# Causal attention: masks written into PSUM by ScalarE instead of added by TensorE, and first-pass scores packed into 36 full banks

**Trace summary.** How to read it: one execution, slowest core, us unless ns; L and a number is a source line. 1 busy time by engine, 2 the same in 40 slices (tenths; PEclk the granted TensorE clock), 3 DMA queues, 4 the chain that set the end, 5 groups by cost and what they waited for, 6 DMA issues and landing times. The chain is left out here.

```text
span 5008.5 us, 125957 instructions
## 1 busy us (share of the span) xinstructions
PE 4584.8 (92%) x51324; PEld 2718.1 (54%) x51324; DVE 3760.3 (75%) x5802; ACT 3480.4 (69%) x5475; POOL 2201.4 (44%) x1271
## 2 busy tenths in 40 slices
PE   6999999969999999999999599789999999999997
PEld 2433444336666666666666234356666666666664
DVE  4877777357888888888887287278888888888884
ACT  1766666537878888887887146378888787888884
POOL 1111010036656565665655010066566565656551
PEclk6999999779999999999999679689999999999998
DMA  4221120000000000000000130000000000000000
GB/s 80 42 42 34 28 41 3 2 32 10 10 7 19 2 24 2 15 10 16 10 6 2 37 52 3 32 10 10 2 15 10 15 10 15 10 2 24 2 6 9
DMA packets 70047, 87.97 MB, mean 18 GB/s; under 512 B 22532, under 2 KB 44288, under 8 KB 68864
## 3 DMA queue, kind: packets, MB, share of 16 engines
q1 hardware_dynamic: 67720, 76.41, 6.6%
q10 hardware_dynamic: 1728, 3.15, 0.4%
HBM read 65.11 MB, written 13.63 MB: 16 GB/s over the span
## 5 line engine op out<-in xcount | busy, mean ns | idle before, releaser
L1097 PE MATMUL ps<-l_wqk,l_xa 128*128 128x512 f32 x1536 | 773.2, 627 | 42.4 <-DVE l_rs L1563 42.0
L691 DVE TENSOR_REDUCE a_pm<-ps 128x1 f32<-128x512 f32 (+3 forms) x912 | 566.7, 658 | 207.0 <-PE ps L585 203.4
L1207 PE MATMUL ps<-l_yb,l_mh 128*128 128x256 f32 x3072 | 710.2, 381 | 2.1 <-issue 2.1
L789 ACT ACTIVATE a_pt<-ps 128x512 f32<-128x512 f32 x864 | 482.5, 600 | 322.0 <-PE ps L591 316.5
L1520 POOL TENSOR_TENSOR l_pn<-l_pe,l_rl 128x1024 f32<-128x1024 f32 x192 | 365.2, 1902 | 558.2 <-DVE l_rl L1601 558.1
L1207 PEld LDWEIGHTS ps<-l_yb,l_mh 128*128 128x128 f32 x3072 | 564.3, 190 | 74.6 <-issue 5.5
L1563 DVE TENSOR_TENSOR l_rs<-ps,l_tab 128x512 f32<-128x512 f32 x768 | 491.0, 681 | 0.0
L1097 PEld LDWEIGHTS ps<-l_wqk,l_xa 128*128 128x128 f32 x1536 | 276.7, 194 | 378.3 <-issue 297.1
L1511 POOL TENSOR_TENSOR l_qkn<-l_rc,l_rn 128x1024 f32<-128x1024 f32 x192 | 386.4, 2013 | 202.9 <-DVE l_rn L1581 202.9
L1503 POOL TENSOR_TENSOR l_rc<-l_rc,l_rs 128x1024 f32<-128x1024 f32 x192 | 451.9, 2354 | 44.6 <-DVE l_rs L1563 44.6
L1571 DVE TENSOR_REDUCE l_ss<-l_sq 128x16 f32<-128x1024 f32 x384 | 464.8, 1211 | 2.8
(11 more groups left out here) (225 smaller groups left out, 9134.9 us busy)
## 6 DMA issues: line engine op xcount, KB each, us to landing
l_wqk<-in_lWqkv SPq DMA_DIRECT2D x24, 512.0 KB, 4.4
scratch<-a_parts SPq DMA_DIRECT2D x12, 768.0 KB, 4.8
a_qs<-scratch SPq DMA_DIRECT2D x72, 128.0 KB
a_ks<-scratch SPq DMA_DIRECT2D x60, 128.0 KB
l_wvt<-in_lWvT SPq DMA_DIRECT2D x12, 512.0 KB, 5.2
l_wo<-in_lWo SPq DMA_DIRECT2D x12, 512.0 KB, 6.7
l_w<-in_lW SPq DMA_DIRECT2D x12, 341.0 KB, 2.9
scratch<-b_parts SPq DMA_DIRECT2D x4, 768.0 KB, 4.9
```

Source lines behind the costliest of these rows:

```text
L691: nc.vector.tensor_reduce(to, src, AX.X, ALU.max).then_inc(s1_free, 1)
L789: nc.scalar.activation(pt[:, K % 3, n - GROUPS[k][0], :], ps[:, 3 + N2 % 3, :], ACT.Exp).then_inc(s2_free, 1)
L1097: last = nc.tensor.matmul(ps[:, x, :], xa[:, u, o:o + P], wqk[:, a * INNER + x * CH:a * INNER + (x + 1) * CH], start=True, stop=True)
L1207: last = nc.tensor.matmul(ps[:, 6, 0:2 * P], mh[:, h, :], yb[:, n % 2, h, :], start=h == 0, stop=h == LH - 1, skip_group_check=True)
```

**Timings so far.**

| what | before |
|---|---|
| time, median of 3 (lowest to highest) | 5014.56 us (4994.25 to 5019.52) |
| span of the profiled execution | 5008.5 us |
| TensorE busy, whole span | 4584.8 us (92%) |
| VectorE busy, whole span | 3760.3 us (75%) |
| ScalarE busy, whole span | 3480.4 us (69%) |
| causal stage a, about 60 to 1000 us | TensorE 882, VectorE 670, ScalarE 556 us busy |

**Reference program.**

```python
scores = jnp.einsum('bhqd,bhkd->bhqk', q, k) * jnp.sqrt(jnp.float32(hd))
causal = jnp.triu(jnp.ones((Lp, Lp), dtype=bool), k=1)
scores = jnp.where(causal, -jnp.inf, scores)
m = jnp.max(scores, axis=-1, keepdims=True)
e = jnp.exp(scores - m)
e = jnp.where(causal, 0.0, e)
w = e / (jnp.sum(e, axis=-1, keepdims=True) + 1e-06)
out = jnp.einsum('bhqk,bhkd->bhqd', w, v)
```

**Modification.** For a diagonal item ScalarE copies the mask (bf16 in SBUF) to the bank as soon as the bank is free, and TensorE adds the scores to it without a mask product. TensorE waits for that copy (masked1, masked) instead of for the free bank. The second pass's mask is written right after the exponential that frees the bank; the first pass's is written three items ahead, after a wait for VectorE's reduction. The first pass's items that were not full (384 columns wide, or 256 and 128 wide in groups) are packed so that a quad has 28 off-diagonal and 8 diagonal items, all of 512 columns; the maxima of each piece go to one of five slots. The second pass's groups are put in another order. The final reduction of the maxima of a quad becomes two instructions.

```diff
@@ -55,27 +55,27 @@
 def first_items():
 
     single = [[(j, qt, 0, CH, False, 0)] for qt in (4, 5, 6, 7) for j in range(4)]
-    single += [[(j, 7, CH, 384, False, 0)] for j in range(4)] + [[(j, 3, 0, 384, False, 0)] for j in range(4)]
-    several = [[(j, 6, CH, 256, False, 256 * (j % 2)) for j in two] for two in ((0, 1), (2, 3))]
-    several += [[(j, 2, 0, 256, False, 256 * (j % 2)) for j in two] for two in ((0, 1), (2, 3))]
-    several += [[(j, 5, CH, P, False, P * j) for j in range(4)], [(j, 1, 0, P, False, P * j) for j in range(4)]]
+    packed = [[(j, 5, CH, P, False, 0), (j, 7, CH, 384, False, P)] for j in range(4)]
+    packed += [[(j, 2, 0, 256, False, 0), (j, 6, CH, 256, False, 256)] for j in range(4)]
+    packed += [[(j, 1, 0, P, False, 0), (j, 3, 0, 384, False, P)] for j in range(4)]
     diag = [[(j, qt, qt * P, P, True, P * j) for j in range(4)] for qt in range(QT)]
+    off = [single.pop(0) if n % 7 in (0, 1, 3, 5) else packed.pop(0) for n in range(28)]
     out = []
-    for n in range(8):
-        out += single[3 * n:3 * n + 3] + diag[n:n + 1]
-    for n, item in enumerate(several):
-        out.insert(6 * n + 5, item)
+    for n in range(QT):
+        out += off[7 * n // 2:7 * (n + 1) // 2] + diag[n:n + 1]
     return out
 
 
 def second_items():
 
     diag = [[(j, kt, kt * P, P, True, P * j) for j in range(4)] for kt in range(QT)]
-    groups = [diag[0:4],
-              [[(j, 0, P, 384, False, 0), (j, 2, 3 * P, P, False, 384)] for j in range(4)],
+    full = [[[(j, kt, CH, CH, False, 0)] for j in range(4)] for kt in range(4)]
+    groups = [[[(j, 0, P, 384, False, 0), (j, 2, 3 * P, P, False, 384)] for j in range(4)],
+              diag[0:4],
               [[(j, 1, 2 * P, 256, False, 256 * (j % 2)) for j in two] for two in ((0, 1), (2, 3))],
+              full[0],
               diag[4:8],
-              *([[(j, kt, CH, CH, False, 0)] for j in range(4)] for kt in range(4)),
+              *full[1:],
               [[(j, 4, 5 * P, 384, False, 0), (j, 6, 7 * P, P, False, 384)] for j in range(4)],
               [[(j, 5, 6 * P, 256, False, 256 * (j % 2)) for j in two] for two in ((0, 1), (2, 3))]]
     items, spans = [], []
@@ -103,6 +103,14 @@
 
 HALVES = half_groups()
 GROUP_OF = [k for k, (lo, hi) in enumerate(GROUPS) for _ in range(lo, hi)]
+SLOTS = 5
+
+
+def max_slot(j, qt, slot):
+
+    return SLOTS * (16 * (qt % 2) + 4 * j + qt // 2) + slot
+
+
 PLAN = (("causal", "a"), ("layers", 0), ("causal", "b"), ("layers", 1))
 
 
@@ -351,7 +359,7 @@
                 vrow = lb("vrow", [P, QT, P])
                 vq = lb("vq", [P, 2, QT, 4, 32])
                 pt = lb("pt", [P, 3, 4, CH])
-                pm = lb("pm", [P, 2, 4 * QT, 3])
+                pm = lb("pm", [P, 2, 4 * QT, SLOTS])
                 nm = lb("nm", [P, 4 * QT])
                 ot = [lb(f"ot{i}", [P, QUADS, SEQ]) for i in range(2)]
                 mask_q = lb("mask_q", [P, P], BF16)
@@ -384,7 +392,7 @@
                 s1_ready, s1_free = sem("c_s1_ready"), sem("c_s1_free")
                 s2_ready, s2_free = sem("c_s2_ready"), sem("c_s2_free")
                 values_done, ot_done, vq_ready = sem("c_values_done"), sem("c_ot_done"), sem("c_vq_ready")
-                gathered, m_step, zeroed = sem("c_gathered"), sem("c_m_step"), sem("c_zeroed")
+                gathered, m_step, zeroed, masked, masked1 = sem("c_gathered"), sem("c_m_step"), sem("c_zeroed"), sem("c_masked"), sem("c_masked1")
                 side_ready, side_free = sem("c_side_ready"), sem("c_side_free")
                 split = [sem(f"c_split{n}") for n in range(4)]
                 weight_step, squared, rstd_done, diag_done, normed, joined = (
@@ -560,12 +568,11 @@
                                 bank1 = N1 % 3
                                 if n == 0 and g % 2 == 0:
                                     pe.wait_ge(stack_in[g % 4 // 2], 192 * (u0 + g // 4 + 1))
-                                if N1 >= 3:
-                                    pe.wait_ge(s1_free, N1 - 2)
                                 diag1 = first[0][4]
                                 if diag1:
-                                    nc.tensor.matmul(ps[:, bank1, :], identb[:], mask_q[:].unsqueeze(1).to_broadcast([P, 4, P]),
-                                                     start=True, stop=False, skip_group_check=True)
+                                    pe.wait_ge(masked1, QT * (4 * u0 + g) + first[0][1] + 1)
+                                elif N1 >= 3:
+                                    pe.wait_ge(s1_free, N1 - 2)
                             if two:
                                 N2 = len(SECOND) * (4 * u0 + g2) + n
                                 rows2, h2, par2 = rows_of(g2, KS)
@@ -573,23 +580,23 @@
                                 bank2 = 3 + N2 % 3
                                 if n == 0:
                                     pe.wait_ge(m_in, 48 * (4 * u0 + g2 + 1))
-                                if N2 >= 3:
-                                    pe.wait_ge(s2_free, N2 - 2)
                                 diag2 = second[0][4]
                                 if diag2:
-                                    nc.tensor.matmul(ps[:, bank2, :], identb[:], mask_k[:].unsqueeze(1).to_broadcast([P, 4, P]),
-                                                     start=True, stop=False, skip_group_check=True)
+                                    pe.wait_ge(masked, QT * (4 * u0 + g2) + second[0][1] + 1)
+                                elif N2 >= 3:
+                                    pe.wait_ge(s2_free, N2 - 2)
                             for x in range(max(len(first), len(second))):
                                 if x < len(first):
                                     j, qt, k0, w, _, at1 = first[x]
                                     ins = nc.tensor.matmul(ps[:, bank1, at1:at1 + w], qs[par][rows, h0 + j, qt * P:(qt + 1) * P],
-                                                           ks[par][rows, h0 + j, k0:k0 + w], start=not diag1, stop=True, skip_group_check=diag1)
+                                                           ks[par][rows, h0 + j, k0:k0 + w], start=not diag1 and at1 == 0, stop=True, skip_group_check=True)
                                     if x == len(first) - 1:
                                         ins.then_inc(s1_ready, 1)
                                 if x < len(second):
                                     j, kt, q0, w, _, at2 = second[x]
                                     ins = nc.tensor.matmul(ps[:, bank2, at2:at2 + w], ks[par2][rows2, h2 + j, kt * P:(kt + 1) * P],
-                                                           qs[par2][rows2, h2 + j, q0:q0 + w], start=not diag2, stop=True, skip_group_check=diag2)
+                                                           qs[par2][rows2, h2 + j, q0:q0 + w],
+                                                           start=not diag2 and at2 == 0, stop=True, skip_group_check=True)
                                     if x == len(second) - 1:
                                         ins.then_inc(s2_ready, 1)
@@ -609,7 +616,7 @@
                             for b, (j, kt, q0, w, diag, at) in HALVES[k][part]:
                                 ins = nc.tensor.matmul(ps[32 * j:32 * j + 32, 6, q0 - c * CH:q0 - c * CH + w], vq[:, G % 2, kt, j, :],
                                                        pt[:, (len(GROUPS) * G + k) % 3, b - lo, at:at + w],
-                                                       start=diag and kt % 4 == 0, stop=True, skip_group_check=True)
+                                                       start=kt == 0 and part == 0 and k % 3 == 0, stop=True, skip_group_check=True)
                             if part == 1:
                                 ins.then_inc(values_done, 1)
 
@@ -668,7 +675,9 @@
                         for g in STEPS:
                             for n in range(len(FIRST)):
                                 scores(g, n)
-                                if n in (1, 2):
+                                if n == 0:
+                                    values(g - 3, len(GROUPS) - 2, 1)
+                                elif n in (1, 2):
                                     values(g - 3, len(GROUPS) - 1, n - 1)
                                 for k in range(len(GROUPS) - 1):
                                     if n in (GROUPS[k + 1][1] - 1, GROUPS[k + 1][1]):
@@ -685,17 +694,28 @@
                             item = FIRST[n]
                             j, qt, k0, w, diag, _ = item[0]
                             dve.wait_ge(s1_ready, N1 + 1)
-                            slot = 1 if diag else 2 if k0 else 0
-                            to = pm[:, g % 2, :, :].rearrange("p (j q) s -> p j q s", j=4)[:, j:j + len(item), qt, slot]
-                            src = ps[:, N1 % 3, 0:len(item) * w].rearrange("p (j n) -> p j n", n=w)
-                            nc.vector.tensor_reduce(to, src, AX.X, ALU.max).then_inc(s1_free, 1)
+                            if diag:
```

(33 more changed lines are left out.)

**Outcome.** New time over old: 1.0293, so slower.

The kernel became slower: 5159.57 us against 5012.67 us for the kernel before (medians of 4), ratio 1.0293 with a 95% interval of 1.0267 to 1.0318. I had forecast 4967 us.

A forecast was written before the change was run, and what follows sets the result against it. ScalarE was to become the limit (32.2 us of work a step), giving 33.3 us a step against 34.6: about 31 us over 24 full steps plus 16 us in the ramps, 47 us less, so 4967 us, range 4895 to 5040.

The forecast's parts named there:

- The length of a copy: Causal stage: 16 ScalarE mask writes of 128x512 a step, priced like an exponential, 0.60 us alone, 9.3 us a step.
- ScalarE's load: Middle of the causal stage: 22.9 + 9.3 = 32.2 us of ScalarE work a step, against about 29.5 for TensorE.
- a remaining 2.4 us: Most that a full step could gain once ScalarE becomes the limit, cut from TensorE's gain of 5 us.
- TensorE's relief: Causal stage: 16 mask products a step removed at 0.3 us each, 4.8 us a step, 154 us over all quads.
- The packing: First pass: two items fewer save one semaphore turn each, perhaps 0.5 us a step; VectorE's cost stays the same.
- The ramps: 8 steps where one pass runs alone: ScalarE has room, about 2 us a step return, 16 us in all.
- The counter-case: ScalarE waits lengthen the chain from reduction to mask to score: step 35.6 us, 5038 us; slower by over 0.5%: 0.23.

**Why the prediction was wrong.**

**The cause.** The change contained a gain of 77 us and a loss of 225 us. With the new packing and order and the masks still made by TensorE the kernel took 4934 us, against about 5012 before; with ScalarE writing all masks, 5160 us. The loss comes from ScalarE's time for the copies, not from TensorE's wait for a mask: with the copies sent to SBUF, and TensorE waiting for none of them, the kernel still took 5148 us, and with neither copies nor mask products 4880 us. The copies fill ScalarE where it has no time left, TensorE starves there, and its granted clock falls to half behind such places; nearly half of the loss goes with that clock.

The length of a copy was not the mistake. In 150 to 600 us of the changed kernel, ScalarE starts one exponential 0.48 us after another; with a second-pass mask between them it takes 1.15 us (435.08 to 436.23 us, for example), and a first-pass mask adds 0.54 us. Eight masks of each kind are thus 8 x 0.67 + 8 x 0.54 = 9.7 us a step, near the 9.3 us predicted. Against the kernel without any masks the 512 copies cost 280 us, 0.55 us each, but that is an average over unlike copies and includes the clock's part.

**ScalarE's load was priced as an average of the step.** This is the step that failed. The prediction added up ScalarE's work over a step (32.2 us with the copies), compared it with TensorE's, and forecast a step of 33.3 us. It became 39.1 us in 150 to 600 us, with ScalarE busy only 79% of 300 to 600 us. A step runs through 36 items, each of which fills one PSUM bank in the first pass of one quad of heads and one in the second pass of an earlier quad, and it has stretches. Over 19 quads, ScalarE was busy 95% of the time and TensorE 61% in items 0 to 6 of the second pass, and 85% and 80% in items 8 to 14: there ScalarE sets the pace, with an exponential and a mask for one item (1.15 us), the masks of the first pass, and the copy that empties bank 6, in its fixed order. The change made these two stretches longer by 2.0 and 1.8 us. In items 15 to 34 ScalarE writes masks of the first pass alone, and they took 17.7 us against 17.0. That the idle time there can't be carried over, because only three banks a pass lie between the engines, fits this but was not tested. The second pass's 256 copies, all in the first two stretches, cost 177 us beside the packing when they alone were moved; the first pass's 256, one every four or five items, cost 25 us. The prediction saw the four masks in a row and their 1.2 us an item, but took it for a part of a remaining 2.4 us and not for the pace of the stretch. The Trainium skill, PSUM — Partial Sum Buffer, section "Engine vs sequencer instructions", says that ScalarE's queue is a strict FIFO (first in, first out); the trace agrees: the copy out of bank 6 ran at 438.37 us behind all the masks ahead of it, ended at 438.96, and the value products that needed the bank started 0.10 us after its end.

**A row or an alternation made little difference.** With most of the second pass's masked items placed at every second item instead of four in a row the kernel took 5141 us, 19 us less. Spreading four of them wider helped more: added to a kernel with the first pass's eight copies a step on ScalarE, four second-pass copies in a row cost 103 us, and four to five items apart 61 us. So both their crowding and their number count. How wide they must stand to cost nothing was not found.

**TensorE's clock was not in the sum.** Its granted clock fell from 0.98 to 0.85 of full speed in 300 to 600 us. In the stretch shown, 434 to 438 us, TensorE was busy for 1.93 of 4.00 us while ScalarE set the pace, and within it the clock went to half speed (1.2 of 2.4 GHz). It had a mean of 0.56 over the next 10 us, and the value products and transposes ran at it while the other engines waited. With 512 mask products added behind ScalarE's masks, which only keep TensorE busy, the clock in 300 to 600 us was 0.96 and the kernel took 5057 us, 102 us less than without that work. The gain shows in two places above all. Behind item 7, after the first row of masks, the interval to the next exponential fell from 3.4 to 1.9 us in each of the 22 steps in which both passes of kind a (the larger causal stage) run, about 33 us. And the last two steps of kind a took 56 us instead of 79. So 102 of the 225 us go with the clock. Over the whole execution the granted clock was then 0.947, as in the kernel with all masks on TensorE, so the other 123 us are hardly the clock: what is left is the waits for ScalarE and the time of the added products themselves, which were not measured apart. The Trainium skill, TensorE: Matmul & The Clock Gate, section "A second HAM failure mode: psum-queue depth-cycling", tells of a kernel that idles briefly between groups of matmuls as it turns from bank to bank, and so swings between half and full clock; the trace agrees: TensorE idled for 0.53 to 0.75 us before the matmuls of each item from 435 to 438 us, and between 400 and 480 us the granted clock of the changed kernel fell to half five times, in little more than two steps.

**TensorE's relief was over-priced threefold.** The prediction took 0.3 us for a mask product, 154 us in all. Taking away all 512 of them, with nothing in their place, gave 54 us (4934 to 4880), 0.11 us each. TensorE was busy for 290.8 of 300 us with them and for 274.5 without, at a clock of 0.97 and 0.94, so part of the relief went into waits and a slower clock; which wait took how much was not tested.

**The packing was under-priced.** The prediction gave it 0.5 us a step. Alone, with the new order of the groups, it brought 77 us. The last item's interval fell from 2.9 to 1.2 us a step: items 36 and 37 of the first pass had no partner in the second, so ScalarE had nothing to do there. The interval of items 8 to 14 fell from 8.1 to 7.0 us as well. That VectorE would gain nothing was right: its reductions were busy for 566.7 us before and 565.9 after. Some of the 77 us is again the clock: the last two steps of kind a took 63 us before, at a mean clock of 0.75, and 49 us with the new packing and order, at 1.00. How the rest divides between packing and order was not measured.

**The ramps gave nothing, and the last one lost.** The prediction returned about 2 us a step, 16 us in all, where one pass runs alone. Where the first pass runs alone, the first reductions of quads 0, 1 and 2 start at 66, 99 and 127 us before and at 65, 99 and 126 us after, so there the masks had not been in the way. Where the second pass runs alone, in the last two steps of kind a, the kernel became 16 us slower, 79 us against 63: the clock fell in the first row of masks and stayed at 0.50 from 1005 to 1077 us, though TensorE was busy for 67.95 of these 72 us. With the masks as TensorE products the same two steps took 49 us at full clock.

**The counter-case had the direction, not the mechanism.** It named a longer chain from reduction to mask to score, a step of 35.6 us and 5038 us. With ScalarE writing only the first pass's masks, which have this chain, the kernel took 25 us more than with all masks on TensorE, so the chain can't be the cause of 225 us. The profile of the changed kernel puts 118 us of idle time before weight loads of the first pass's scores down to these masks; yet the kernel in which TensorE waits for no mask took only 12 us less. Taking away the wait that a profile names need not shorten anything, where another stands right behind it.

**Small slips in the sum.** 16 copies at 0.60 us are 9.6 us, not 9.3; 34.6 less 4.8 and 0.5 us is 29.3 us, not 29.5; and both passes run together in 28 steps (22 of kind a, 6 of kind b), not 24. Each is worth 7 us or less in the forecast, and they partly cancel.

**What to carry to other kernels.**

Price work that is moved to another engine in the stretch where it lands, not over the step: where that engine has no idle time between its items and only a few buffers lie between it and its neighbours, a copy can cost its full length and more. Here 256 copies in crowded stretches cost 177 us and 256 spread over the step 25 us, in an engine that was idle a third of the time. Look also at what stands behind it in the same queue. And before TensorE is relieved, ask what its clock does when it waits: here nearly half of the loss went with the clock, and adding useless products won 102 of 225 us back. Look for such places over the whole span: the last two steps of kind a, which no average over the middle shows, lost 30 of the 225 us. A change of several parts is to be run in its parts; the new packing and order alone were worth 1.5%.

**What the runs showed of the hardware.**

- A ScalarE copy of 128x512 bf16 from SBUF costs 0.60 us into PSUM and 0.63 us into SBUF, about as long as an exponential from PSUM (0.59). Back to back, an exponential starts 0.48 us after another exponential and 0.54 us after a copy; a copy that waits for the exponential before it starts 0.61 us after it (medians of 150 to 600 us).
- The granted clock of TensorE fell to half in the stretch from 434 to 438 us, in which TensorE was busy for 1.93 of 4.00 us in pieces and its longest wait before a weight load was 0.89 us.
- The granted clock stayed at 0.50 from 1005 to 1077 us although TensorE was busy for 67.95 of the 72 us. With products added, TensorE was busy for 53.1 of 56.0 us in the same two steps, at a clock of 1.00.
- More work on TensorE made the kernel faster: 512 more products of 512 columns, 102 us less.
